# Second attention: the negated row maxima added by a product over 128 rows in place of one row

**Profiler page.** One profiled execution on the slowest core, in us unless ns is written; L12 is line 12 of the kernel. 1 busy time (PEld: TensorE's weight loads), 2 busy tenths in 40 slices (PEclk: granted clock), 3 DMA queues, 4 the chain that ended last, 5 costly groups with the idle time before them and its releaser, 6 DMA issues. The chain is left out here.

```text
span 1237.7 us, 25663 instructions
## 1 busy us (share of the span) xinstructions
PE 1104.3 (89%) x7981; PEld 862.1 (70%) x7981; DVE 878.2 (71%) x1768; ACT 726.7 (59%) x1367; POOL 676.1 (55%) x666
## 2 busy tenths in 40 slices
PE   6799999999999999999999996679994898989996
PEld 5587787787778778778777875455663675666664
DVE  6776776777677677677767774646446468988997
ACT  4465665666666566566656654553242686777774
POOL 3276676676666667667666664200220376676773
PEclk9899999999999999999999999886797699999998
DMA  5324434353253443435325321000000021112101
GB/s 112 73 63 93 98 83 93 75 112 76 64 117 70 87 103 80 97 75 108 79 64 117 70 64 38 10 1 1 1 1 21 18 88 52 51 56 92 56 1 35
DMA packets 57720, 80.18 MB, mean 65 GB/s; under 512 B 26515, under 2 KB 38734, under 8 KB 56654
## 3 DMA queue, kind: packets, MB, share of 16 engines
q1 hardware_dynamic: 55478, 79.17, 26.8%
q10 hardware_dynamic: 2208, 0.59, 0.2%
HBM read 19.63 MB, written 1.11 MB: 17 GB/s over the span
## 5 line engine op out<-in xcount | busy, mean ns | idle before, releaser
L589 POOL TENSOR_TENSOR probs_lo<-probs 128x512 f16<-128x512 f32 x384 | 400.0, 1056 | 268.6 <-ACT probs L437 267.2
L457 DVE TENSOR_REDUCE maxes<-bank_m 128x1 f32<-128x512 f32 x512 | 349.3, 688 | 170.9 <-PE bank_m L268 163.6
L437 ACT ACTIVATE probs<-bank_s 128x512 f32<-128x512 f32 x512 | 300.5, 597 | 74.9 <-PE bank_s L356 60.7
L349 PE MATMUL bank_s<-qa,ka 128*128 128x512 f32 x512 | 227.9, 445 | 2.8 <-DVE v_parts L501 2.5
L1217 POOL TENSOR_TENSOR hidden_lo<-hidden,hidden_hi 128x512 fp32r<-128x512 f32 x111 | 173.6, 1587 | 96.7 <-ACT hidden_hi L1366 96.5
L268 PE MATMUL bank_m<-ka,qa 128*128 128x512 f32 x512 | 211.4, 413 | 8.0 <-DVE maxes L457 6.7
L291 PE MATMUL bank_o<-v_now,probs 128*128 128x129 f16 x2048 | 217.0, 221 | 1.6 <-DVE probs_lo L529 1.6
L356 PE MATMUL bank_s<-qb,kb 65*128 65x512 f32 x512 | 207.9, 406 | 0.0
L287 PE MATMUL bank_o<-v_now,probs_lo 128*128 128x65 f16 x2048 | 201.6, 193 | 0.0
L291 PEld LDWEIGHTS bank_o<-v_now,probs 128*128 128x128 bf16 x2048 | 171.9, 97 | 42.6 <-issue 38.6
L268 PEld LDWEIGHTS bank_m<-ka,qa 128*128 128x128 f32 x512 | 158.8, 310 | 39.4 <-DVE maxes L457 16.5
(11 more groups left out here) (225 smaller groups left out, 1655.8 us busy)
## 6 DMA issues: line engine op xcount, KB each, us to landing
qa<-tq_hi SPq DMA_DIRECT2D x64, 256.0 KB, 4.0
v_now<-v_parts SPq DMA_DIRECT2D x32, 260.0 KB, 2.3
ka<-tk_hi SPq DMA_DIRECT2D x32, 256.0 KB, 2.9
ka<-tk_lo SPq DMA_DIRECT2D x32, 256.0 KB, 4.9
kb<-tk_hi SPq DMA_DIRECT2D x32, 256.0 KB, 5.0
qb<-tq_lo SPq DMA_DIRECT2D x32, 256.0 KB, 5.1
gates_on_all<-gate_rows SPq DMA_DIRECT2D x8, 1024.0 KB, 4.3
e_raw<-in_L_ffn_ew_dram SPq DMA_DIRECT2D x16, 256.0 KB, 4.9
```

Of the source, the lines that this page charges most:

```text
L349: nc.tensor.matmul(bank_s[u % 2][:], ka[h][:, ks], qa[h][:, qs], start=True, stop=False)
L437: nc.scalar.activation(probs[:, c, u, :], bank_s[u % 2][:], ACT.Exp, scale=SCALE).then_inc(exp_done, 1)
L457: nc.vector.tensor_reduce(maxes[:, j // 2, j % 2:j % 2 + 1], bank_m[j % 2][:], AX.X, ALU.max).then_inc(m_reduced, 1)
L589: nc.gpsimd.tensor_tensor(probs_lo[:, c, u, :], p, hi, ALU.subtract).then_inc(lo_pool, 1)
```

**Starting point.**

- time, median of 3 runs: 1244.08 us (1239.37 to 1245.21)
- the profiled execution: its time, its span: 1239.83 us, 1237.7 us
- TensorE (PE) busy over the whole span: 1104.3 us (89%)
- VectorE (DVE) busy: 878.2 us (71%)
- ScalarE (ACT) busy: 726.7 us (59%)
- GpSimd (POOL) busy: 676.1 us (55%)
- first and last product of ones by the row of maxima start at: 852.3 us, 927.3 us
- 879.4 to 932 us: TensorE busy, VectorE busy, mean granted clock: 50.66 us, 29.00 us, 0.99
- line 1045, VectorE, one maximum over 128 x 512 (mean): 691 ns
- line 874, one low half: VectorE, GpSimd (means): 770 ns, 1042 ns

**Computes.**

```python
def _L1_attn_ref(q, wq, wk, wv, wo):
    SCALE = float(np.sqrt(128 / 16))
    Q = jnp.einsum('bsd,ed->bse', q, wq)
    K = jnp.einsum('bsd,ed->bse', q, wk)
    V = jnp.einsum('bsd,ed->bse', q, wv)
    scores = jnp.einsum('bqe,bke->bqk', Q, K) / SCALE
    attn = jax.nn.softmax(scores, axis=-1)
    out = jnp.einsum('bqk,bke->bqe', attn, V)
    out = jnp.transpose(out, (0, 2, 1)).reshape(B, S, D)
    return jnp.einsum('bsd,ed->bse', out, wo)
...
x = _layernorm(x + _L1_attn_ref(x, ...), axis=-1)
```

**Change tried.** The tile of ones grows from 1 x 128 to 128 x 128, all ones, and the row of negated maxima becomes a tile of 128 x 2048 that GpSimd clears at the start of the stage. The DMA still writes the maxima into partition 0 only. The first of the four products is then a contraction over 128 partitions, 127 of which hold zeros. Waits on the two fillings are added: before the first row DMA, the first `scores`, and on VectorE before the first split.

```diff
--- before.py
+++ after.py
@@ -834,7 +834,7 @@
         hi = {w: sb(f"{w}1_hi", [P, S], F32R) for w in "qk"}
         lo = {w: sb(f"{w}1_lo", [P, S], F32R) for w in "qk"}
         V = sb("v1_parts", [P, T, VW], F16)
-        ones, row = sb("ones_row", [1, P], F32R), sb("negmax_row", [1, S], F32R)
+        ones, row = sb("ones_square", [P, P], F32R), sb("negmax_row", [P, S], F32R)
         maxes, negmax = sb("maxes1", [P, T, HALVES]), sb("negmax1", [P, T], F32R)
         probs = sb("probs1", [P, 2, TB, CH])
         probs_lo = sb("probs1_lo", [P, 2, TB, CH], F16)
@@ -876,15 +876,17 @@
 
         @block.gpsimd
         def _(pool):
+            nc.gpsimd.memset(row[:].bitcast(F32), 0.0).then_inc(ones_ready, 1)
             for step in range(STEPS):
                 for kt in range(0, TB, 2):
                     make_lo(nc.gpsimd, pool, step, kt, lo_pool)
 
         @block.sync
         def _(sp):
+            sp.wait_ge(ones_ready, 3)
             for c in range(CK):
                 sp.wait_ge(c_ready, c + 1)
-                sp.dma_start(row[:, c * CH:(c + 1) * CH].bitcast(F32).rearrange("o (p t) -> o p t", t=4),
+                sp.dma_start(row[0:1, c * CH:(c + 1) * CH].bitcast(F32).rearrange("o (p t) -> o p t", t=4),
                              negmax[:, 4 * c:4 * c + 4].bitcast(F32)).then_inc(row_in[c], 16)
 
         @block.tensor
@@ -935,6 +937,8 @@
             def scores(step, kt):
                 b = step // HALVES
                 bk = bank(S0 + TB * step + kt)
+                if step == 0 and kt == 0:
+                    pe.wait_ge(ones_ready, 3)
                 if kt == 0:
                     pe.wait_ge(row_in[step], 16)
                 ks, qs = slice(b * N + kt * P, b * N + (kt + 1) * P), slice(step * CH, (step + 1) * CH)
@@ -1026,9 +1030,9 @@
         @block.vector
         def _(dve):
             ln.start(dve)
-            nc.vector.memset(ones[:].bitcast(F32), 1.0)
+            nc.vector.memset(ones[:].bitcast(F32), 1.0).then_inc(ones_ready, 1)
             nc.vector.memset(V[:, :, P:P + 1], 1.0).then_inc(ones_ready, 1)
-            dve.wait_ge(ones_ready, 1)
+            dve.wait_ge(ones_ready, 3)
             for n in range(2 * CK):
                 w, c = "qk"[n // CK], n % CK
                 cs = slice(c * CH, (c + 1) * CH)
```

**Outcome.** Faster: a run takes 2.4% less time than it did.

The changed kernel takes 1212.11 us (median of 4 runs, 1210.93 to 1215.38) against 1244.01 us for the kernel before; the ratio is 0.9763, 95% interval 0.9736 to 0.979. Its profiled execution took 1210.93 us with a span of 1208.9 us, 28.8 us less than before. Run once more beside the kernel before on one chip, the same pair gave 1215.87 against 1240.32 us, a ratio of 0.9792 (0.977 to 0.9814).

A forecast was written before the change was run, and what follows sets the result against it. TensorE was taken to set the pace in the second attention. Savings of 12.7 us (first ten groups) and 8.1 us (later groups), 20.8 us, less 2 us for waits, gave 1244.1 - 18.8, about 1225 us, range 1217 to 1235.

The forecast's parts named there:

- The surcharge belongs to few rows: Second attention's groups: the one-row product costs 0.56 us a group extra (0.37 at 2.4 GHz), gone with 128 rows, 13.7 us in all.
- the strongest case against: Second attention: surcharge belongs to the float32 product there, clock stays, clearing delays first split 3 us: 1247 us; no own chance.
- The reason given: One-row product's own slot and both neighbours in a group: the weight load isn't hidden there; 0.56 us a group at 1.2 GHz.
- The clock term: First ten groups: gapless groups may raise the clock about 4 us after the first; 14.4 instead of 27.1 us, saving 12.7.
- Eight groups had been set at 1.26 us: First ten groups, after two at the low clock: eight at about 1.26 us each, as VectorE's work now presses.
- The 22 later groups: Second attention after the first ten groups: the surcharge of 0.37 us a group goes, 22 x 0.37 = 8.1 us saved.
- The 2 us for new waits: Second attention: 2 us taken off the saving for new waits on VectorE and the exponentials.
- the clearing on GpSimd: Clearing 128 x 2048 elements falls into 6.6 us in which VectorE waits anyway; charged nothing.
- all behind and ahead of the groups unchanged: Stretches ahead of and behind the second attention's groups: the prediction's sum has no term for them.
- without the earlier clock: Whole kernel, if the clock does not rise earlier in the first ten groups: 1231 us.

**Why the prediction was wrong in size and right in direction.**

**What was forecast.** 1225 us, range 1217 to 1235, with 18.8 us saved. It came to 1212.1 us, 31.9 us less by the medians and 28.8 us less by the traces, and to 24.5 us less in the repetition (1215.9 against 1240.3 us). The direction, the place and the mechanism held; the sum had no term for anything outside the attention's groups.

**The main cause.** Two things in one stage. A group is four products for one key tile and, in 21 of the 32 groups, one product for the maxima. A product of one row among products of 128 rows widened three steps: from the product ahead to itself, from itself to the next, and from the next to the one after. Together that is 0.56 us a group at 1.2 GHz and 0.37 us at 2.4 GHz. And with those groups TensorE, though busy all the time, stayed at 1.2 GHz through all 27.1 us of the first ten groups; the clock rose only behind the first products by V. With 128 rows a group is five even steps (1.17 us at 2.4 GHz), the clock rose 3.4 us after the first group, and the ten groups ahead of the first product by V fell from 27.1 to 13.2 us. The 22 later ones, at 2.4 GHz in both kernels but for 1.5 us, gave another 8.6 us.

**The surcharge belongs to few rows (step right).** It was taken from the distance between starts, and the strongest case against was that it belonged to the float32 product in this place. With the same product over 65 partitions the gaps were gone (1214.2 us); over 64 they were back unchanged (1231.6 us, with the kernel before at 1240.7 us). It is a step between 64 and 65 rows, not a slope. Part of it could have been read before: in the kernel before, products over 65 rows in the first attention stand among products over 128 in even steps of 0.23 and 0.24 us. The reason given, that the weight load isn't hidden there, held too: the loads of the one-row product and of the next start with their products and not ahead of them. The step at 64 rows fits what the Trainium skill, page TensorEngine Tiling (Array Packing), section Tiling Modes, states: a change of the tiling mode drains TensorE, while a change of tile within a mode does not; its list has 64 rows as the widest row tile short of the whole array. The trace agrees, and puts the price of going there and back at 0.37 us at 2.4 GHz. Nor is much saved by the narrow load: at 2.4 GHz one partition took 182 ns, 128 take 187 to 192 ns. By the Trainium skill, page TensorE: Matmul & The Clock Gate, section LDWEIGHTS (loading the stationary operand), the columns set the time of a load and not the contraction; the trace agrees to within 10 ns.

**The clock term (step right, size 12.7 forecast, 13.9 and 13.4 us measured).** It was forecast that groups without gaps bring the clock up after about 4 us; it took 3.4, 4.4 and 4.8 us in three traces. With the one-row product kept and the clock held at 2.4 GHz up to the first group, by added products whose results are never read, the ten groups took 15.4 us and the kernel 1227.7 us against 1240.7: 11.7 us of the 13.9 us are the clock, got with every gap in place. The rest is the gaps less the first 3.4 us that still ran at 1.2 GHz. Eight groups had been set at 1.26 us for fear that VectorE would press; they took 1.17 us, so VectorE did not.

**The 22 later groups (step right).** 8.1 us forecast, 8.6 and 8.7 us measured. With the gaps in place and the clock at 2.4 GHz throughout, the same stretch took 8.2 us more than in the changed kernel (48.4 against 40.2 us); the rest is the clock's late rise in the kernel before.

**The 2 us for new waits (near in size).** They came to 1.3 and 1.6 us, and not among the groups but behind them, where TensorE waits 7.1 instead of 5.0 us for the last low halves of the exponentials. No cost of the clearing on GpSimd, 1.8 us long, shows, as forecast: the first group came no later after the stage's start.

**The step that failed: all behind and ahead of the groups unchanged.** The sum put nothing for it and gave no reason. Together the terms above make 13.9 + 8.6 - 1.3 = 21.2 us, and 20.5 us in the repeated pair of traces, 2.4 and 1.7 us above the 18.8 us forecast. The larger part of the miss is outside. The first stretch of the mixture of experts, with the same code, took 26.6 and 25.9 us against 31.6 us, since its clock was up 4 us after its first products and not 22 us after. The stretch ahead of the groups gave another 1.7 and 1.2 us; in other variants with the same code up to there it took from 23.4 to 25.2 us, against 25.1, so this is not shown to belong to the change. The last 3.1 us, between 31.9 and 28.8, are the difference between medians and traces: the kernel before read 1244.0 us beside the first measurement and 1240.3 to 1240.7 us in the two later ones, where the changed kernel, and the one with 65 rows, took 1215.9 and 1214.2 us. One smaller slip: without the earlier clock the forecast's own terms give 1230.4 us, or 1232.4 us with the 2 us for waits, and not 1231.

**What stays open.** Whether the change causes the early rise in the mixture isn't shown. Three traces of kernels without any gaps have it, five others do not, and among those is one with the first 8 groups on one row and 24 on 128, so it is not the kind of product that stands last. In the kernel before and in the changed one alike TensorE waits about 12 us for a DMA ahead of that stretch (12.1 and 12.2 us). One run speaks for chance: of the four runs of the kernel with all one-row products and the added ones, three took 1227.6 to 1229.3 us at a mean clock of 0.965 to 0.966, and one 1221.6 us at 0.972. That is about 15 us less at 1.2 GHz (an estimate from mean clock and span) and 6 us less time, much as an early rise in the mixture would give, though this run has no trace to place it. No run moved the mixture's start by itself, which would tell whether its place in time decides.

**What to carry to other kernels.**

A product over 64 or fewer partitions (1 and 64 were measured) among products over 128 isn't small: pad it with zeros to more than 64 rows (65 and 128 were measured), or look at the starts around it, as its own duration (0.50 against 0.40 us) shows only a part. Judge the clock by the granted clock and not by the busy share, since 27.07 busy us of 27.10 ran at 1.2 GHz here. Where TensorE waits for another engine just ahead of dense work, added products whose results nobody reads may be worth their place: here they took 13.0 us off the kernel that kept its one-row products. When a change moves the clock, its gain needn't end with its stage: read the granted clock of the next stages in more than one trace before a sum is closed.

**What the runs showed of the hardware that was not expected.**

With the same gaps, 2.73 us a group at 1.2 GHz, the clock rose 10.2 us after the first group where the narrow product had 64 rows (one trace), and not within 27.1 and 27.2 us where it had one (two traces). All runs of the two kernels on that chip agree: the mean clock of the four with 64 rows was 0.958 to 0.963, that of the seven of the kernel before 0.951 to 0.955. So the gaps alone don't tell when the clock rises; what else counts was not tested. Without gaps the rise took 3.4, 4.4 and 4.8 us in three traces. With 8 one-row groups ahead of them it came only 2.8 us after the first group of 128 rows, 24.5 us after the first group of all. And once at 2.4 GHz, one-row groups with gaps held it for all 15.4 us of the ten groups.
